# Even and odd channels interleaved in the product banks, and carried state brought in by TensorE

**Profiler page.** How to read it: one execution, slowest core, us unless ns; L and a number is a source line. 1 busy time by engine, 2 the same in 40 slices (tenths; PEclk the granted TensorE clock), 3 DMA queues, 4 the chain that set the end, 5 groups by cost and what they waited for, 6 DMA issues and landing times. The chain is left out here.

```text
span 25622.3 us, 562693 instructions
## 1 busy us (share of the span) xinstructions
PE 20933.8 (82%) x141828; PEld 10630.3 (41%) x141828; DVE 19939.3 (78%) x24115; ACT 17118.4 (67%) x48102; POOL 9785.0 (38%) x22607
## 2 busy tenths in 40 slices
PE   8777777775788888888888888888888888888555
PEld 5455555553333333333333333333333333333333
DVE  4566666664799999998998999999989999898222
ACT  3344443443788888888888888888888888886111
POOL 0000000001455555555555555555555555553111
PEclk9888888887899999999999999999999999999777
DMA  4322222222222222222222222222222222221222
GB/s 149 105 74 72 74 73 72 73 73 58 53 50 50 52 52 52 51 51 50 52 51 51 50 50 52 52 52 52 50 50 51 51 50 50 50 51 38 77 74 73
DMA packets 4264327, 1545.09 MB, mean 60 GB/s; under 512 B 3422705, under 2 KB 4064882, under 8 KB 4260995
## 3 DMA queue, kind: packets, MB, share of 16 engines
q1 hardware_dynamic: 4260995, 1507.12, 26.6%
HBM read 996.62 MB, written 509.55 MB: 59 GB/s over the span
## 5 line engine op out<-in xcount | busy, mean ns | idle before, releaser
L1560 DVE TENSOR_TENSOR_SCAN s_hs<-s_dA,s_wB_ps 128x480 f32<-128x480 f32 x14336 | 15344.3, 1134 | 1603.2 <-ACT s_wB_ps L1747 1403.7
L1757 ACT ACTIVATE s_dA<-s_dt_ps,s_A_sb 128x224 f32<-128x224 f32 x28672 | 10605.8, 474 | 641.1 <-DVE s_hs L1560 613.2
L1621 PE MATMUL s_wB_ps<-s_x_diag,s_b_rows 126*128 126x224 bf16 x28672 | 7149.2, 396 | 465.6 <-DVE s_hs L1560 384.3
L1634 PE MATMUL s_dt_ps<-s_dt_rows,s_pick 72*128 72x448 bf16 x14336 | 4772.9, 382 | 1605.1 <-ACT s_dA L1757 1535.2
L1409 POOL TENSOR_TENSOR s_own<-s_fan,s_mask 128x224 f32<-128x224 f32 x3584 | 2250.2, 628 | 6666.5 <-ACT s_fan L1769 6655.7
L1621 PEld LDWEIGHTS s_wB_ps<-s_x_diag,s_b_rows 126*128 126x128 bf16 x28672 | 2761.2, 115 | 4534.4 <-DVE s_hs L1560 2665.7
L1647 PE MATMUL s_fan_ps<-s_hs,s_c_cols 128*32 128x224 f32 x57344 | 3790.3, 381 | 2.7 <-DVE s_hs L1560 2.7
L1634 PEld LDWEIGHTS s_dt_ps<-s_dt_rows,s_pick 72*128 72x128 bf16 x14336 | 1787.5, 125 | 4001.1 <-ACT s_dA L1757 3483.9
L1747 ACT ACTIVATE s_wB_ps<-s_hs 128x64 f32<-128x64 f32 x5376 | 1626.4, 303 | 1520.9 <-PE s_wB_ps L1621 1509.4
L1647 PEld LDWEIGHTS s_fan_ps<-s_hs,s_c_cols 128*32 128x32 f32 x57344 | 1735.0, 111 | 1349.8 <-issue 842.2
L942 ACT ACTIVATE b_probs<-b_scores,b_neg_max 128x256 f32<-128x256 f32 x1568 | 722.0, 473 | 2055.7 <-DVE b_neg_max L699 2055.7
(11 more groups left out here) (194 smaller groups left out, 21450.3 us busy)
## 6 DMA issues: line engine op xcount, KB each, us to landing
s_x_diag<-XR SPq DMA_DIRECT2D x6272, 36.0 KB
s_x_halo<-XI SPq DMA_DIRECT2D x672, 224.0 KB, 3.8
b_k_sel<-KT SPq DMA_DIRECT2D x1568, 64.0 KB, 1.9
b_v_sel<-VN SPq DMA_DIRECT2D x1568, 64.0 KB, 2.2
DTR<-s_dts SPq DMA_DIRECT2D x1344, 56.0 KB, 4.1
XR<-s_xs SPq DMA_DIRECT2D x2352, 32.0 KB, 1.9
s_dt_rows<-DTR SPq DMA_DIRECT2D x896, 84.0 KB
Y<-s_y_sb SPq DMA_DIRECT2D x896, 64.0 KB, 2.2
```

What stands on the lines that cost most here:

```text
L1560: nc.vector.tensor_tensor_scan(hs[:, j % RING, i, :, :].rearrange("p d t -> p (d t)"), dA[u % 2][:, st, HP * half + i, :, :].rearrange("p ...
L1621: last = nc.tensor.matmul(by_time[:, 1 + TAU * g:1 + TAU * g + TAU, :], b_rows[v][:, (NG * st + g) * PAIRS_B + p, :], x_diag[u % 2][:, :, ...
L1634: nc.tensor.matmul(dt_ps[:, f % 2, 0:T].rearrange("p (d n) -> p d n", d=2), pick[:, 2 * f // QD, :], dt_rows[v][:, d:d + 2, :], start=True ...
L1757: step = nc.scalar.activation(dA[u % 2][:, :, :, d, 1:SL].rearrange("n s p t -> n p s t"), dt_ps[:, f % 2, i * T // 2:(i + 1) * T // 2].re ...
```

**Timings so far.**

| what | value |
|---|---|
| median of three runs | 25613.28 us (25579.25 to 25625.88) |
| the profiled execution's own time | 25624.05 us |
| its span | 25622.3 us |
| PE busy | 20933.8 us, 82% |
| DVE busy | 19939.3 us, 78% |
| ACT busy | 17118.4 us, 67% |
| POOL busy | 9785.0 us, 38% |
| PE, DVE, ACT busy in 9000 to 23900 us | 12972.7, 13296.3, 12284.1 us of 14900 |
| granted TensorE clock there | 0.95 |

**Task.**

```python
proj = x @ w_x                               # x: gelu of a depthwise 3x3 convolution
dt_raw, Bm, Cm = jnp.split(proj, [R, R + N], axis=-1)
dt = jax.nn.softplus(dt_raw @ w_dt + dt_bias)
def step(h, inp):
    xt, dtt, Bt, Ct = inp
    dA = jnp.exp(dtt[:, :, None] * A)
    h = dA * h + (dtt * xt)[:, :, None] * Bt[:, None, :]
    y = jnp.einsum('bdn,bn->bd', h, Ct)
    return (h, y)
```

**Modification.** In the PSUM banks the channels of a tile are now stored as pairs, the even and the odd one of a pair side by side at each token slot. The products of two image pairs lie against each other across the border of the two banks, and one scan takes the even channels of both, the next the odd ones, each with a step of two elements. Decays and states in SBUF are split in even and odd halves, each contiguous. The carried state is added by two float32 matmuls against the identity at the end of `outer`; ScalarE's `seed` is gone. One semaphore count per tile replaces two, for the products and for the scans. The pieces of the convolution stand at other slots: each channel tile takes 13 slots and not 16, its three pieces stay four slots apart, and the later steps of a row move with it (two small copies and a subtraction by one or two slots). The loads of the halo move to channel groups 1, 2 and 4, and waits for `seeded` become waits for `wB_ready`.

```diff
-        CONV, LOW, BC, TURN, QUART, QLEN = 16, 60, 65, 72, 76, 12
+        CONV, LOW, BC, TURN, QUART, QLEN = 13, 53, 59, 66, 71, 13
...
-        dA = [sb(f"dA{v}", [P, NST, PAIRS_B, GD, SL]) for v in range(2)]
+        dA = [sb(f"dA{v}", [P, NST, 2, PAIRS_B, GD // 2, SL]) for v in range(2)]
...
-        hs = sb("hs", [P, RING, HP, GD, SL])
+        hs = sb("hs", [P, RING, 2, HP, GD // 2, SL])
...
+        def products(j):
+
+            whole = wB_ps[:, j % 2, :, :].rearrange("p b n -> p (b n)")
+            return whole[:, BANK - GD * SL:BANK + GD * SL]
+
+        def product_slots(j, b):
+
+            return products(j)[:, b * GD * SL:(b + 1) * GD * SL].rearrange("p (m t q) -> p t m q", t=SL, q=2)
...
@@ keep_carry (GpSimd)
-                pool.wait_ge(scanned, 2 * NJ * (NDG * y + u) + 2 * j + 2)
-                nc.gpsimd.tensor_tensor(carry[:, u, half, :, :], hs[:, j % RING, :, :, TS],
-                                        ones[:, 0:HP * GD].rearrange("p (b d) -> p b d", b=HP), ALU.mult
+                pool.wait_ge(scanned, NJ * (NDG * y + u) + j + 1)
+                nc.gpsimd.tensor_tensor(carry[:, u, half, :, :].rearrange("p b (m q) -> p q b m", q=2),
+                                        hs[:, j % RING, :, :, :, TS],
+                                        ones[:, 0:HP * GD].rearrange("p (q b m) -> p q b m", q=2, b=HP), ALU.mult
                                         ).then_inc(carried, 1)
...
@@ scan (VectorE)
-                dve.wait_ge(seeded, K + 1)
-                dve.wait_ge(wB_ready, 2 * K + 2)
+                dve.wait_ge(wB_ready, K + 1)
...
-                for i in range(HP):
-                    nc.vector.tensor_tensor_scan(
-                        hs[:, j % RING, i, :, :].rearrange("p d t -> p (d t)"),
-                        dA[u % 2][:, st, HP * half + i, :, :].rearrange("p d t -> p (d t)"),
-                        wB_ps[:, j % 2, i, 0:GD * SL], 0.0, ALU.mult, ALU.add).then_inc(scanned, 1)
+                for q in range(2):
+                    last = nc.vector.tensor_tensor_scan(
+                        hs[:, j % RING, q, :, :, :].rearrange("p b m t -> p (b m t)"),
+                        dA[u % 2][:, st, q, HP * half:HP * half + HP, :, :].rearrange("p b m t -> p (b m t)"),
+                        products(j).rearrange("p (n q) -> p q n", q=2)[:, q, :], 0.0, ALU.mult, ALU.add)
+                last.then_inc(scanned, 1)
...
@@ outer (TensorE)
+                wait(pe, scanned, K - 1)
                 for i in range(HP):
-                    wait(pe, scanned, 2 * K + i - 3)
                     p = HP * half + i
-                    by_time = wB_ps[:, j % 2, i, 0:GD * SL].rearrange("p (d t) -> p t d", t=SL)
                     for g in range(NG):
-                        last = nc.tensor.matmul(by_time[:, 1 + TAU * g:1 + TAU * g + TAU, :],
-                                                b_rows[v][:, (NG * st + g) * PAIRS_B + p, :],
-                                                x_diag[u % 2][:, :, NG * st + g, p, :],
-                                                start=g == 0, stop=g == NG - 1, skip_group_check=True)
-                    last.then_inc(wB_ready, 1)
+                        nc.tensor.matmul(product_slots(j, i)[:, 1 + TAU * g:1 + TAU * g + TAU, :, :],
+                                         b_rows[v][:, (NG * st + g) * PAIRS_B + p, :],
+                                         x_diag[u % 2][:, :, NG * st + g, p, :].rearrange("k t (m q) -> k t m q", q=2),
+                                         start=g == 0, stop=False, skip_group_check=True)
+                if j < 2:
+                    wait(pe, carried, 2 * (NDG * (y - 1) + u) + j + 1)
+                for i in range(HP):
+                    if j < 2:
+                        state = carry[:, u, j, i, :]
+                    else:
+                        state = hs[:, (j - 2) % RING, :, i, :, TS].rearrange("k q m -> k m q")
+                    last = nc.tensor.matmul(product_slots(j, i)[:, 0, :, :], ident[:, :], state,
+                                            start=False, stop=True, skip_group_check=True)
+                last.then_inc(wB_ready, 1)
...
@@ contract (TensorE)
-                            hs[:, (2 * st + p // HP) % RING, p % HP, :, 1 + TAU * g:1 + TAU * g + TAU],
+                            hs[:, (2 * st + p // HP) % RING, :, p % HP, :, 1 + TAU * g:1 + TAU * g + TAU
+                               ].rearrange("k q m t -> k m q t"),
...
@@ ScalarE
-            def seed(y, u, j):
-
-                K = NJ * (NDG * y + u) + j
-                act.wait_ge(wB_ready, 2 * K + 2)
-                if j < 2:
-                    wait(act, carried, 2 * (NDG * (y - 1) + u) + j + 1)
-                    state = carry[:, u, j, :, :]
-                else:
-                    state = hs[:, (j - 2) % RING, :, :, TS]
-                start = wB_ps[:, j % 2, :, 0:GD * SL].rearrange("p b (d t) -> p b d t", t=SL)[:, :, :, 0]
-                nc.scalar.activation(start, state, ACT.Copy).then_inc(seeded, 1)
...
-                            dA[u % 2][:, :, :, d, 1:SL].rearrange("n s p t -> n p s t"),
+                            dA[u % 2][:, :, d % 2, :, d // 2, 1:SL].rearrange("n s p t -> n p s t"),
...
-                        seed(y, u, j)
```

More of the change, by code:

```diff
@@ L1051, in phase_scan @@
         RING = 4
+        BANK = 512
         ident = sb("ident", [P, P])
@@ L1095, in phase_scan @@
         xs = [sb(f"xs{j}", [P, NTT, DN], BF16) for j in range(NSP)]
-        wB_ps = ps("wB_ps", [P, 2, HP, 512])
+        wB_ps = ps("wB_ps", [P, 2, HP, BANK])
         dt_ps = ps("dt_ps", [P, 2, 512])
@@ L1120, in phase_scan @@
         carried = sem("carried")
-        seeded = sem("seeded")
         wB_ready = sem("wB_ready")
@@ L1144, in phase_scan @@
         w_x = a["L1_conv_w_x"].rearrange("(t p) n -> p t n", p=P)
-        A_log = hs[:, 0, :, :, :].rearrange("p b d s -> p (b d s)")[:, 0:DT * P].rearrange(
+        A_log = hs[:, 0, :, :, :, :].rearrange("p q b m s -> p (q b m s)")[:, 0:DT * P].rearrange(
             "p (t h n) -> p t h n", t=DT, h=2)
-        pick_f = hs[:DROW, 1, :, :, :].rearrange("p b d s -> p (b d s)")[:, 0:NQ * P].rearrange(
+        pick_f = hs[:DROW, 1, :, :, :, :].rearrange("p q b m s -> p (q b m s)")[:, 0:NQ * P].rearrange(
             "p (q h n) -> p q h n", q=NQ, h=2)
@@ L1272, in load_bc @@
                 wait(sp, b_stored, 32 * NSP * NSP * (y + 1))
-                wait(sp, seeded, TILES * (y - 1) + 1 if not isinstance(y, int) or y > 0 else 0)
+                wait(sp, wB_ready, TILES * (y - 1) + 1 if not isinstance(y, int) or y > 0 else 0)
                 for x in range(TAU):
@@ L1311, in row_of_tokens @@
                                 sp.wait_ge(x_stored[j], 32 * TAU * (y + 2))
-                        wait(sp, seeded, NJ * unit)
+                        wait(sp, wB_ready, NJ * unit)
                         load_x(y if u + 1 < NDG else after, (u + 1) % NDG, (u + 1) % 4)
@@ L1318, in row_of_tokens @@
                         load_steps(y if u + 2 < NDG else after, (u + 2) % NDG, u % 2)
-                    if ahead and u in (1, 3, 5):
-                        load_halo(newer, (u + 1) // 2)
+                    if ahead and u in (1, 2, 4):
+                        load_halo(newer, (1, 2, 4).index(u) + 1)
                     if more and 2 <= u < 9:
@@ L1371, in _ @@
                 nc.gpsimd.memset(c_cols[v][:, :, :, :, :], 0.0).then_inc(s_ready, 1)
-                nc.gpsimd.memset(dA[v][:, :, :, :, :], 0.0).then_inc(s_ready, 1)
+                nc.gpsimd.memset(dA[v][:, :, :, :, :, :], 0.0).then_inc(s_ready, 1)
             nc.gpsimd.memset(dtx[:, :], 0.0).then_inc(s_ready, 1)
@@ L1449, in split_steps @@
             def split_steps(n, s):
-                if s == QUART:
+                if s == QUART + 1:
                     pool.wait_ge(row_act, by_act(n, "bs1"))
@@ L1490, in split_steps @@
                     nc.gpsimd.tensor_tensor(dts[2][:, :], rest[:, :], dts[1][:, :], ALU.subtract).then_inc(row_pool, 1)
-                if t > 0 and o == 0:
+                if t > 0 and o == 1:
                     pool.wait_ge(row_act, by_act(n, f"xs1{t - 1}"))
@@ L1573, in rest_steps @@
                 t, o = (s - QUART) // QLEN, (s - QUART) % QLEN
-                if 0 <= t < DT and o == 10:
+                if 0 <= t < DT and o == 11:
                     dve.wait_ge(row_act, by_act(n, f"xs0{t}"))
@@ L1640, in contract @@
                 q = NST * (NDG * y + u) + st
-                pe.wait_ge(scanned, 4 * q + 4)
+                pe.wait_ge(scanned, 2 * q + 2)
                 wait(pe, fan_taken, q)
@@ L1753, in decay @@
                     if f == 0:
-                        wait(act, scanned, 2 * NJ * (unit - 1))
+                        wait(act, scanned, NJ * (unit - 1))
                     for i in range(2):
@@ L1801, in row_steps @@
                                          ACT.Copy).then_inc(row_act, 1)
-                if s == TURN + 3:
+                if s == QUART - 1:
```

(6 more changed lines are left out.)

**Outcome.** New time over old: 1.0459, so slower.

| | median of the runs | ratio to before |
|---|---|---|
| before, measured beside it | 25,601.0 us | |
| the changed kernel | 26,754.8 us (26,719.1 to 26,877.1) | 1.0459, 95% interval 1.0423 to 1.0494 |

The change makes the kernel slower by 1,154 us. The profiled execution spans 26,734.4 us. The first table of groups is part 5 of its page (busy, mean ns of one | idle before, releaser); its scans and products answer those of the earlier trace rows, the state matmuls (L1641, each tile's two matmuls as four passes of 32 columns) stand where ScalarE's copy stood. The L1641 rows shown are the passes that read the state where the scan left it; a quarter of the passes read a saved copy and form a group of their own.

A forecast was written before the change was run, and what follows sets the result against it. VectorE's scans were taken to set the pace, a 15,270 us floor left untouched. About 700 us of the 1603 us idle ahead of them were to go: 25,613 - 700 = about 24,900 us, range 24,300 to 25,700 us.

The forecast's parts named there:

- The scans set the floor, and a step of two changes nothing: VectorE, scan stage: 14336 scans beginning 1.065 us apart make a 15,270 us floor; scans at a step of two take the same time.
- Products into neighbouring words are cheaper, by 0.25 to 0.35 us a tile: TensorE's product matmuls: PSUM words 60 bytes apart make 224 columns take 396 ns; pairs side by side save 0.25 to 0.35 us.
- The four float32 passes cost 0.3 to 0.4 us a tile: TensorE, carried state: two float32 matmuls per tile, two passes each; 0.3 to 0.4 us estimated from 0.60 us with 128 columns.
- So TensorE's work stays about equal, and 700 of 1603 us of idle time go: TensorE and VectorE: cheaper products offset the passes; about 700 us of the 1603 us idle ahead of the scans go.
- a slow stretch: TensorE running late: four product matmuls took 1.67 us and not 0.93, and there idle time stands ahead of the scans.
- The hand-over to ScalarE falls away, and its late copies no longer hold up a scan: ScalarE's state copy: 0.28 us behind the products and 1626 us of work removed; 1404 us of scan idle ended with it.
- Evener pieces of convolution help a little: Convolution pieces: spreading them more evenly was to help a little; no separate size given.
- The other side: TensorE: pairs don't speed writes, passes cost 0.5 us; 2.57 us a tile, 27,050 us; chance of slower 0.24.

**Why the prediction was wrong.**

I had forecast 24,900 us, and the kernel took 26,755 us against 25,601 us before. Built up part by part, the change is:

| kernel | time | over before | granted clock, 9,000 to 23,500 us |
|---|---|---|---|
| before | 25,601 to 25,605 us | | 0.96 |
| pairs of channels alone | 25,385.9 us | -219 us | 0.90 |
| state on TensorE alone (one run) | 26,050.4 us | +446 us | 0.97 |
| 13 slots alone | 26,361.5 us | +757 us | 0.94 |
| pairs and 13 slots | 25,963.9 us | +360 us | 0.88 |
| pairs and state on TensorE | 26,504.1 us | +899 us | 0.85 |
| all three, as changed | 26,754.8 us | +1,154 us | 0.86 |

**The main cause** is the carried state on TensorE (two float32 matmuls a tile, shown as four passes) together with the cheaper products. It costs 1,118 us on top of the pairs (899 + 219), where the same matmuls cost 446 us with the dear products; the other 672 us come only with both. In a stop of some 2 us on TensorE, behind a table reload of ScalarE, the clock falls to 1.2 GHz in either kernel (1.96 us with pairs and state, 2.19 us before). Before, such stretches lasted 4.8 us; with pairs and state they lasted 20.5 us on average and up to 102 us. In them TensorE was shown busy nearly all the time and still needed 6.19 us for two tiles whose scans need 4.3 us. That the clock is a cause and no by-product was shown by adding work: with one spread matmul per tile issued twice, the kernel with pairs and state got about 100 us faster (ratio to before 1.0309, 1.0292 to 1.0327, against 1.0361, 1.0334 to 1.0388), and its time at the half clock fell from 5,122 to 2,724 us. A second doubled matmul left the clock alone and cost 765 us. So the shortened stretches had cost some 760 to 860 us, by estimate. **The second cause** is the slots: 255 us on top of the other two, 757 us alone. Once a row ScalarE and TensorE wait for transfers that are issued too late for the moved steps; with two of these issued earlier the slots alone cost 385 us, a third wait took their place (some 236 us, by estimate), and some 150 us stay open.

Point by point:

- *The scans set the floor, and a step of two changes nothing.* Right: 1132 ns against 1134 ns.
- *Products into neighbouring words are cheaper, by 0.25 to 0.35 us a tile.* Right: at the full clock four took 0.73 us before and 0.40 us after, from their start to the start of what follows, 0.33 us less (shown with their overlap, 0.93 and 0.56 us).
- *The four float32 passes cost 0.3 to 0.4 us a tile.* Right at the full clock: the matmuls behind them begin 0.38 us after they do. Each is shown as 0.55 us with its overlap.
- *So TensorE's work stays about equal, and 700 of 1603 us of idle time go.* This is the step that failed: the idle time rose by 1,233 us, to 2,836 us. The sum itself came out, 0.33 us less and 0.38 us more a tile, and even at the half clock two tiles' work stayed about equal (6.08 us before, an estimate from one stretch, and 6.19 us after). What the forecast took as given was how long that clock stays. With pairs and state at the old slots the scan stage's time at the full clock, divided by the tiles whose scans began in it, is 2.16 us, against 2.31 us before; over 7168 tiles that would be a gain of more than 1,000 us. But 5,122 us passed at the half clock where it had been 1,413, at 3.9 us a tile. The forecast named a slow stretch and asked only what four matmuls cost in it, not how long it lasts.
- *The hand-over to ScalarE falls away, and its late copies no longer hold up a scan.* The copies are gone, but that was worth less than the matmuls in their place cost: the state alone on TensorE made the kernel 446 us slower (one execution). ScalarE's late exponentials, as behind a table reload, still stop TensorE, and the state now queues behind the matmuls that wait for them.
- *Evener pieces of convolution help a little.* Wrong. Alone they cost 757 us: once a row ScalarE waited some 7 us for a store, and TensorE some 3 us for a halo. I looked at the pieces and not at the transfers tied to them.
- *The other side: pairs don't speed the writes and the passes cost 0.5 us, 27,050 us.* The time was near by luck: the writes did get faster, the passes cost 0.38 us, and much of the loss came from the clock and the transfers, which this path does not name.

The Trainium skill, "TensorE: Matmul & The Clock Gate", section "HAM oscillation — how this bites in real kernels", describes clocks that fall again in waits between groups of matmuls. The traces agree on the fall; it came within waits of 1.96 and 2.19 us, shorter than the 3 to 5 us of that section's example. The section "Part 1: The HAM clock gate" of the same page has activity release the throttle; here TensorE was shown busy for 20.00 of 20 us at 0.50 in windows following each other, and the full clock came back only 65 us after it had fallen, so by the measurement being shown as busy did not bring it back at once. Why the clock stays low with these matmuls, and why one more per tile shortens that, stays open: no run changed the passes' weights, their type or their place in the order.

**What to carry to other kernels.**

Read from the trace how long TensorE's stretches at the half clock last, and measure a change of its mix of matmuls before a sum is believed: a step that was neutral in the sum at either clock turned stumbles of 5 us into stretches of 20 us on average and up to 102 us. Change one thing at a time: the pairs alone, with the copies left on ScalarE, made the kernel 219 us faster. Whoever moves a step in a software pipeline has to move the transfers that feed and free it, and has to look at what shares their queue.

**What the runs showed of the hardware.**

- Matmuls of 224 columns that write float32 words 60 bytes apart in PSUM took 0.93 us for four at the full clock; with pairs of neighbouring words they took 0.56 us (0.73 and 0.40 us from start to start). A VectorE scan that reads at a step of two across the border of two banks took 1132 ns against 1134 ns.
- A load of the 128 x 128 float32 identity was shown as 218 ns on average, twice the 105 ns of a bf16 load, around passes of only 32 columns (means over both clocks).
- With pairs and state on TensorE at the old slots, TensorE stayed at 1.2 GHz for up to 102 us while shown busy for 19.5 to 20.0 of each 20 us, and that kernel got some 0.4% faster when a redundant matmul was added to each tile.
